# Two-layer transformer on one core: TensorE jobs given other places in the order of a batch

## Chip, core and metric

One core of a Trainium2 chip runs the whole program. The metric is the device time of one execution in microseconds (us), the median of several runs.

## What is computed

For each of 8 sequences of 512 tokens with width 128 (all matrices arrive in fp32):

```python
x = L0_attn_x
xn = _layernorm(x, axis=-1)
x = x + _L0_attn_ref(xn, gamma, w_qkv, w_out, pm_k, pm_v) + _L0_ffn_ref(xn, Wg, Wu, Wd, Wr, temperature)
xn = _layernorm(x, axis=-1)
x = x + _L1_attn_ref(xn, w_qkv, w_out) + _L1_ffn_ref(xn, Wg, bg, W1, b1, W2, b2)
```

Layer 0's attention has 16 heads of 64 in windows of 64 tokens, causal, with 16 persistent keys and values per head put ahead of each window. Its feed-forward part runs 8 gated experts (`silu(gate) * up`, then a down product), weighted by a routing that needs a small product (`x @ Wr`), a sigmoid and two exponentials. Layer 1's attention has 16 heads of 8 over all 512 tokens with rotary positions, and its feed-forward part has 8 GELU experts of which one is chosen per token.

## The kernel before

The order of the work is written out by hand, once per engine, in one program per engine (`block.tensor`, `block.scalar`, `block.gpsimd`, `block.vector`, `block.sync`). Engines meet only in counting semaphores. Seven PSUM banks are shared by all results of TensorE; `claims()` (lines 121 to 228) lists the jobs in TensorE's order, and `bank_plan()` gives each the bank that was claimed longest ago, with the semaphore that must have been reached before the bank may be written again (`claim` waits for it). So a job that is moved also changes which bank each later job gets, and what it waits for.

A batch `b` (one sequence) goes through these stages on TensorE, with work of batch `b+1` and `b-1` put between:

1. **Layer 0, half a = 0**: the scores of the persistent keys (`pm_scores`, lines 686 to 692: a product with `selpm` and one with `gpm`), from b = 1 on the turning of the last batch's attention output (`turn_out1`), four score tiles (L701, L705), experts 0 and 1 (`expert0`: a product that spreads the routing weight, `wb`, then `gate` and `up` of three products each, at L513 to L515), the softmax denominators (L718, L723), `down0(0)` (L529), the eight queries of half 1 (`queries`), expert 2, `spreads0` (L663: the inverse denominators spread over the rows), `rough0` (L555 to L569: rough scores whose maxima VectorE takes), `down0(1)`, `weighted_values0` (L674, L680), the turned maxima (`maxT`), expert 3, and down and output products.
2. **Half a = 1**: the same with experts 4 to 7, without queries and rough products, and with the first two queries of batch `b+1` ahead of `down0(7)`.
3. **Layer 1 up to the slots**: norm, turning, products for rotary positions, experts 0 to 5 of layer 1 (`hidden`), the rough products of the next batch.
4. **The slot loop** (lines 833 to 858), `SLOTS` = 69 slots. Slots 0 to 43 make one rough score job each (L797, L800), 11 per group of four heads. VectorE takes each job's maxima (L1421), and after 11 jobs splits them into two bf16 parts (L1427 to L1429). One slot later TensorE turns them (`maxT1`, in slots 11, 22, 33 and 44, L522), VectorE copies them (L1434), and SyncE stores and loads them as extra rows of the queries (L468, L470). From slot 19 on a scores job (L812) is made per slot, ScalarE takes its exponential (L976), GpSimd zeroes above the diagonal (L1067), and four times per group of heads `values_job` (L828) uses the result, the last time in slot 65. After two groups the sums are copied by ScalarE and turned (`o1`, slots 44 and 66).
5. **After the slots**: the values of half 0 of batch `b+1` (`values0`, four tiles of three products), and its turned routing weights (`turn_weights`, which waits for the last step of the routing, L1231).

In the slot loop of the kernel before, layer 1's experts 6 and 7 stand in slots 2 and 8 (`EXPERT_AT`), the turning of the next batch's normed input in slot 44 (`TURN_X`, `turn_x`), and its routing product in slot 46 (`TURN_Z`, `route_product`, L586). The routing's steps on VectorE (`route_zone`, then from `ROUTE_AT` = 52 on the others) are slotted in the same way, and ScalarE copies the turned input in slot `TURN_X`.

On VectorE, an expert of layer 0 is three elementwise passes (`glu_fn`, L1314, L1317, L1321); `maxima0` (L1145 to L1154) takes the maxima of the rough products; `normalize0` (L1329) scales a block of attention output; `split_h` (L1102, L1104, L1133) splits the next batch's turned input into the parts that its queries use, and `normalize` (L1409, L1413) finishes layer 1's attention.

Of the kernel before, what the change touches and what calls it, by code (L numbers as in the profile page):

```python
# [95 lines left out]
LOADED = 3  # L96
TURN_X, TURN_Z = 44, 46
TURN_MAX = 15
# [3 lines left out]

EXPERT_AT = {2: 6, 8: 7}

# [16 lines left out]
def claims():  # L121
# [41 lines left out]
    for b in range(BATCH):  # L163
        more = b + 1 < BATCH
        for a in range(2):
            add(b, ("pm_scores", a), "pm_probs", a + 1)
# [11 lines left out]
            expert(b, 4 * a + 2)  # L178
            spread_jobs(b, a)
            if a == 0:  # L180
                rough_jobs(b, 1)
            pv_jobs(b, a)
# [20 lines left out]
        for slot in range(SLOTS):  # L203
# [12 lines left out]
            if slot == TURN_Z and more:  # L216
                add(b + 1, "z", "route0", 1)
            for g in range(NG):
                if slot == maxima_slot(g) + MAX_TURN:
# [3 lines left out]
        if more:  # L223
            v_jobs(b + 1, 0, range(NT))
            add(b + 1, "wT", "wT_copied", 1)
# [27 lines left out]
def build(nc, ins, out):  # L253
    plan = PLAN
    with ExitStack() as ctx:
# [236 lines left out]
        def _(pe):  # L492
# [104 lines left out]
            def add_out1(up):  # L597
                pe.wait_ge(sem["ocT_copied"], up("ocT_copied", 1))
                add_product(ocT, wo1, False, True).then_inc(sem["out1_added"], 1)

            order = [job for job, _, _ in claims()]

# [26 lines left out]
            for b in range(BATCH):  # L629
# [54 lines left out]
                for a in range(2):  # L684

                    o = claim(("pm_scores", a))
                    if a == 0:
                        pe.wait_ge(sem["hT_copied"], up("hT_copied", 1))
                    pe.wait_ge(sem["maxT_copied"], up("maxT_copied", a + 1))
                    pe.matmul(o, selpm[:, :], gmT[:, :], start=True, stop=False, skip_group_check=True)  # L690
                    pe.matmul(o, gpm[:, P * a:P * (a + 1)], hT[:, :], start=False, stop=True, skip_group_check=True)\
                        .then_inc(sem["pm_scores"], 1)
                    if a == 0 and b:
                        turn_out1(up_last, claim_last)
# [36 lines left out]
                    if a == 0:  # L731
                        rough0(up, claim, 1)
                    down0(4 * a + 1)
                    weighted_values0(a)
# [98 lines left out]
                for slot in range(SLOTS):  # L833
# [14 lines left out]
                    if slot == TURN_Z and more:  # L848
                        route_product(up_next, claim_next)
                    for g in range(NG):  # L850
                        if slot == maxima_slot(g) + MAX_TURN:
# [16 lines left out]
        def _(scalar):  # L868
# [9 lines left out]
            def values0(b, a, tiles):  # L878
                for t in tiles:
                    copy(upto(b), v[:, t, :], bank(b, ("v", a, t)), "v_made", NT * a + t + 1, "v_copied")  # L880

            def route_tanh(up):
# [15 lines left out]
            for b in range(BATCH):  # L898
# [14 lines left out]
                for a in range(2):  # L913
                    scalar.wait_ge(sem["pm_scores"], up("pm_scores", a + 1))
                    scalar.activation(ppm[:, :], bank(b, ("pm_scores", a)), ACT.Exp).then_inc(sem["pm_probs"], 1)
                    if a == 0 and b:
                        copy(upto(b - 1), ocT, bank(b - 1, "ocT"), "ocT_made", 1, "ocT_copied")
# [13 lines left out]
                    if a == 0:  # L931
                        queries(b, 1, range(HH))
                    tanh0(4 * a + 2)
                    for t in range(NT):
                        spread0(a, t)
                    tanh0(4 * a + 3)
                    if a == 0:
# [23 lines left out]
                for slot in range(SLOTS):  # L961
# [112 lines left out]
        def _(dve):  # L1074
# [231 lines left out]
            for b in range(BATCH):  # L1306
# [28 lines left out]
                for a in range(2):  # L1335
# [211 lines left out]
```

## Time and profile before

| | |
|---|---|
| median of 3 runs | 1305.7 us (1305.48 to 1305.96) |
| the profiled execution's own time | 1303.87 us |
| its span, first to last instruction | 1302.1 us |
| mean granted TensorE clock | 0.979 |
| busy: TensorE products | 1149.8 us (88%) |
| busy: TensorE weight loads | 808.6 us (62%) |
| busy: VectorE | 840.6 us (65%) |
| busy: ScalarE | 548.0 us (42%) |
| busy: GpSimd | 303.3 us (23%) |

The span is what the profiler saw between the first and the last instruction of that one execution; its own time has 1.8 us more around it. Busy shares are means over stages that differ, and products are pipelined, so that a TensorE that is busy is not at its peak. A batch takes about 153 us: layer 0's half 0 of the third batch starts at 225 us, that of the fourth at 378 us.

### The profile page before, as it was taken

What the parts mean: (1) busy time and instruction counts of PE and PEld (TensorE: products, weight loads), DVE (VectorE), ACT (ScalarE), POOL (GpSimd) and SP (SyncE); (2) the same over time, 40 slices, a digit from 0 to 9 for tenths busy, and PEclk for the clock granted to TensorE, in tenths of its full rate; (3) what the DMA queues carried; (4) which work ended last, traced back from release to release, by engine and by line L of the source; (5) the groups of instructions that cost most, each with busy time, mean ns of one, the idle gap of its engine ahead of it and who ended that gap; (6) DMA issues with size and microseconds to landing.
All of it is one profiled execution on the core that took longest, in us unless ns stands there. A gap on an engine that the chain in (4) does not pass through costs nothing.

```text
span 1302.1 us, 26548 instructions
## 1 busy us (share of the span) xinstructions
PE 1149.8 (88%) x10585; PEld 808.6 (62%) x10672; DVE 840.6 (65%) x1895; ACT 548.0 (42%) x985; POOL 303.3 (23%) x615
## 2 busy tenths in 40 slices
PE   2579988999899989999889997999989998899887
PEld 2457764777557774577646774477745776467753
DVE  7764587547865487645875478664876459764563
ACT  0243336433463425633364333733356432653135
POOL 6121114220250203411052101512025110431113
PEclk9889999999999999999999999999999999999899
DMA  6000030002100030000300012000300003000030
GB/s 246 18 1 3 25 71 15 19 2 72 29 27 2 1 87 24 18 2 8 81 23 18 3 49 51 11 19 1 86 16 26 3 1 87 15 18 2 29 70 10
DMA packets 34634, 41.97 MB, mean 32 GB/s; under 512 B 3560, under 2 KB 29296, under 8 KB 34480
## 3 DMA queue, kind: packets, MB, share of 16 engines
q1 hardware_dynamic: 34512, 40.27, 11.6%
q8 instruction: 85, 1.39, 0.4%
q14 instruction: 37, 0.30, 0.1%
HBM read 25.06 MB, written 15.20 MB: 31 GB/s over the span
## 4 chain that ended last, share of the span: by engine, by line
PE 65%; DVE 21%; DMA 5%; ACT 4%; issue 4%; POOL 1%; SPq 0%; DVEq 0%; POOLq 0%; ACTq 0%
PE banks L529 10%; PE banks L513 6%; PE banks L514 6%; PE banks L515 6%; PE banks L828 5%; DVE mx L1421 5%; PE banks L680 4%; PE banks L800 4%; PE banks L705 4%; PE banks L812 3%; PE banks L522 3%; DMA KS<-scratch 3%; PE banks L723 2%; ACT big L976 2%; DMA scratch<-big 2%
## 5 line engine op out<-in xcount | busy, mean ns | idle before, releaser
L1421 DVE TENSOR_REDUCE mx<-banks 128x1 f32<-128x384 f32 (+3 forms) x352 | 205.5, 633 | 52.2 <-PE banks L800 50.6
L976 ACT ACTIVATE big<-banks 128x512 f32<-128x512 f32 (+1 forms) x352 | 177.2, 560 | 131.7 <-PE banks L812 129.4
L1067 POOL TENSOR_SCALAR_AFFINE_SELECT big<-big 128x128 f32<-128x128 f32 (+2 forms) x352 | 122.2, 347 | 454.7 <-ACT big L976 445.0
L871 ACT ACTIVATE big<-banks 128x512 f32<-128x512 f32 x192 | 114.7, 598 | 175.1 <-PE banks L515 160.4
L1049 POOL TENSOR_SCALAR_AFFINE_SELECT big<-big 64x512 f32<-64x512 f32 x128 | 83.7, 654 | 314.0 <-ACT big L923 299.7
L800 PE MATMUL banks<-KS,QS 96*128 96x384 bf16 (+3 forms) x512 | 120.9, 306 | 20.3 <-DMA KS<-scratch 11.3
L812 PE MATMUL banks<-QS,KS 98*128 98x256 bf16 (+3 forms) x512 | 115.5, 305 | 1.9 <-DMA QS<-mrows 1.4
L828 PE MATMUL banks<-big 128*32 128x512 f32 (+3 forms) x1024 | 97.4, 453 | 13.4 <-POOL big L1067 13.0
L1314 DVE SCALAR_TENSOR_TENSOR glu<-act,banks 128x512 f32<-128x512 f32 x64 | 43.9, 686 | 100.1 <-ACT act L905 98.5
L1329 DVE TENSOR_TENSOR oT<-banks,spread 128x512 f32<-128x512 f32 x64 | 44.3, 692 | 93.7 <-PE banks L529 64.2
L957 ACT ACTIVATE act<-banks,small 128x512 f32<-128x512 f32 x64 | 44.0, 688 | 143.4 <-PE banks L515 143.4
L905 ACT ACTIVATE act<-banks 128x512 f32<-128x512 f32 x64 | 38.3, 598 | 155.1 <-PE banks L515 155.1
L923 ACT ACTIVATE big<-banks 64x512 f32<-64x512 f32 x128 | 75.7, 591 | 13.2 <-PE banks L705 10.5
L529 PE MATMUL banks<-wd,glc 128*128 128x128 f32 x512 | 72.3, 284 | 6.4 <-DVE glc L1321 6.4
L797 PE MATMUL banks<-mask,identb 128*128 128x128 bf16 x384 | 75.5, 224 | 0.0
L529 PEld LDWEIGHTS banks<-wd,glc 128*128 128x128 f32 x512 | 63.3, 191 | 18.4 <-DVE glc L1321 12.5
L529 PEld LDWEIGHTS banks<-w,act 128*128 128x128 f32 x512 | 66.5, 192 | 6.7 <-ACT act L957 2.3
L812 PEld LDWEIGHTS banks<-QS,KS 98*128 98x128 bf16 x512 | 45.5, 100 | 38.6 <-issue 12.8
L529 PE MATMUL banks<-w,act 128*128 128x128 f32 x512 | 68.4, 276 | 0.0
L513 PE MATMUL banks<-hTs,aq 128*128 128x512 f32 x128 | 54.0, 422 | 15.2 <-DVE gpm L1285 15.2
L1138 DVE CAST big<-big 128x512 f16<-128x512 f32 x128 | 50.2, 425 | 25.9 <-ACT big L871 25.7
L705 PE MATMUL banks<-big,hT 128*64 128x512 f32 x256 | 65.6, 592 | 0.0
(233 smaller groups left out, 2321.2 us busy)
## 6 DMA issues: line engine op xcount, KB each, us to landing
scratch<-big SPq DMA_DIRECT2D x16, 384.0 KB, 2.6
QS<-scratch SPq DMA_DIRECT2D x32, 192.0 KB, 4.1
KS<-scratch SPq DMA_DIRECT2D x32, 192.0 KB, 4.9
scratch<-big SPq DMA_DIRECT2D x16, 256.0 KB, 2.2
xin<-in_x SPq DMA_DIRECT2D x8, 256.0 KB, 2.8
x<-in_x SPq DMA_DIRECT2D x8, 256.0 KB, 3.0
scratch<-big SPq DMA_DIRECT2D x16, 128.0 KB, 1.8
out<-hn SPq DMA_DIRECT2D x8, 256.0 KB, 2.5
```

The source lines that it names most:

```text
L513: pe.matmul(o, w[0], m[0], start=first, stop=False, skip_group_check=True)
L514: pe.matmul(o, w[1], m[0], start=False, stop=False, skip_group_check=True)
L529: mm = pe.matmul(ysum[:, P * t:P * (t + 1)], tokens[:, P * t:P * (t + 1)], w, start=(first and t == 0), stop=last, skip_group_check=True)
L705: mm = pe.matmul(o[SEG * w:SEG * (w + 1), :].rearrange("p (h q) -> p h q", h=HH), hT[:, k:k + SEG], q32[:, :, k:k + SEG], start=False, sto ...
L800: mm = pe.matmul(o[:, w * j:w * (j + 1)], QS[0:MROW, g % LOADED, h0 + j, P * t:P * (t + 1)], KS[0:MROW, g % LOADED, h0 + j, 0:w], start=Fa ...
L812: mm = pe.matmul(o[:, w * j:w * (j + 1)], KS[0:MROW + 2, g % LOADED, h0 + j, P * i:P * (i + 1)], QS[0:MROW + 2, g % LOADED, h0 + j, P * i: ...
L828: mm = pe.matmul(o[32 * h:32 * h + 32, P * i:S], v1[:, i, GH * g + h, :], ring[:, (NEJ * g + n) % RING, w * (h - h0):w * (h - h0 + 1)], st ...
L871: scalar.activation(dst, src, ACT.Copy).then_inc(sem[done], 1)
L976: scalar.activation(ring[:, m % RING, 0:w * k], bank(b, ("scores1", m))[:, 0:w * k], ACT.Exp)\
L1049: pool.affine_select(out=block_, in_=block_, compare_op=ALU.is_ge, fill=0.0, base=0, pattern=[[0, HH], [1, SEG]], channel_multiplier=-1).t ...
L1067: pool.affine_select(out=block_, in_=block_, compare_op=ALU.is_ge, fill=0.0, base=0, pattern=[[0, k], [1, P]], channel_multiplier=-1).then ...
L1421: dve.reduce_max(mx1[:, 0, t, h0:h0 + k], bank(b, ("rough1", slot))[:, 0:w * k].rearrange("p (h k) -> p h k", h=k), AX)\
```

## The change

Five things are given other places; no operation is added or taken away, and each instruction has the same shape as before.

- **Expert 2 of layer 0** goes behind the spreads and the rough products on TensorE. ScalarE takes its tanh after the four copies of the spreads, and VectorE its three passes after `maxima0(b, 1)`.
- **`split_h`** on VectorE goes from behind the last `normalize0` of half 1 to ahead of expert 6's passes.
- **Experts 6 and 7 of layer 1** go from slots 2 and 8 to slots 5 and 11, the second just ahead of the turned maxima.
- **The next batch's `turn_x` and `route_product`** go from slots 44 and 46 to slot 22, ahead of the turned maxima of that slot; ScalarE's copy and VectorE's `route_zone` go with them.
- **`pm_scores(0)`** of every batch but the first goes into slot 62 of the batch before, its exponential on ScalarE into slot 63, and **the first tile of `values0`** into slot 65, ahead of the turned sums.

```diff
-TURN_X, TURN_Z = 44, 46
+TURN_X, TURN_Z = 22, 22
+PM_AT = 62
...
-EXPERT_AT = {2: 6, 8: 7}
+EXPERT_AT = {5: 6, 11: 7}
...
-                    o = claim(("pm_scores", a))
...
-                    if a == 0 and b:
+                    if a or b == 0:
+                        pm_scores(up, claim, a)
+                    else:
                         turn_out1(up_last, claim_last)
...
-                    expert0(4 * a + 2)
-                    spreads0(a)
-                    if a == 0:
+                        spreads0(0)
                         rough0(up, claim, 1)
+                        expert0(2)
+                    else:
+                        expert0(6)
+                        spreads0(1)
...
+                    if slot == PM_AT and more:
+                        pm_scores(up_next, claim_next, 0)
+                    if slot == values_slot(NG - 1) and more:
+                        values0(up_next, claim_next, 0, range(1))
...
-                    values0(up_next, claim_next, 0, range(NT))
+                    values0(up_next, claim_next, 0, range(1, NT))
...
-                    tanh0(4 * a + 2)
+                    if a:
+                        tanh0(6)
                     for t in range(NT):
                         spread0(a, t)
+                    if a == 0:
+                        tanh0(2)
...
+                    if slot == PM_AT + 1 and more:
+                        pm_probs(b + 1, 0)
...
-                    glu_fn(4 * a + 2)
                     if a == 0:
                         maxima0(b, 1)
+                    elif more:
+                        split_h(up_next)
+                    glu_fn(4 * a + 2)
                     normalize0(a, 0)
...
-                    if a and more:
-                        split_h(up_next)
                     glu_fn(4 * a + 3)
```

The list in `claims()` is changed in the same way. Line numbers below L600 move by 8 and later ones by up to 28 in the new kernel.

TensorE, half 0 of layer 0, behind the last query: `wT,selw` and the rows with `xTs` are expert 2, `rd,selr` the spreads, and `gpm,hT` to `hT,big` the rough products. Before:

```order
L636 MATMUL banks<-wT,selw 128x512
L513 MATMUL banks<-xTs,wg 128x512
L514 MATMUL banks<-xTs,wg 128x512
L515 MATMUL banks<-xTs,wg 128x512
L513 MATMUL banks<-xTs,wu 128x512
L514 MATMUL banks<-xTs,wu 128x512
L515 MATMUL banks<-xTs,wu 128x512
L663 MATMUL banks<-rd,selr 128x128 x16
L555 MATMUL banks<-gpm,hT 128x128 x4
L561 MATMUL banks<-mask,identb 64x512 x2
L569 MATMUL banks<-hT,big 64x64 x16
```

And now:

```order
L680 MATMUL banks<-rd,selr 128x128 x16
L563 MATMUL banks<-gpm,hT 128x128 x4
L569 MATMUL banks<-mask,identb 64x512 x2
L577 MATMUL banks<-hT,big 64x64 x16
L569 MATMUL banks<-mask,identb 64x512 x2
L577 MATMUL banks<-hT,big 64x64 x16
L569 MATMUL banks<-mask,identb 64x512 x2
L577 MATMUL banks<-hT,big 64x64 x16
L569 MATMUL banks<-mask,identb 64x512 x2
L577 MATMUL banks<-hT,big 64x64 x16
L653 MATMUL banks<-wT,selw 128x512
L513 MATMUL banks<-xTs,wg 128x512
```

The spreads now follow the queries at once, and expert 2 comes after the last rough product.

VectorE, half 1 of layer 0, from the inverse denominators (`rd`) on; `glu` and `glc` are an expert's passes, `hTs` and `hT` the split. Before:

```order
L1343 RECIPROCAL rd<-banks 128x128
L1314 SCALAR_TENSOR_TENSOR glu<-act,banks 128x512
L1317 TENSOR_TENSOR glu<-glu,banks 128x512
L1321 TENSOR_TENSOR glc<-glu,banks 128x512
L1329 TENSOR_TENSOR oT<-banks,spread 128x512 x4
L1102 CAST hTs<-hT 128x512
L1104 TENSOR_TENSOR hTs<-hT,hTs 128x512
L1133 CAST hT<-hT 128x512
```

And now:

```order
L1371 RECIPROCAL rd<-banks 128x128
L1130 CAST hTs<-hT 128x512
L1132 TENSOR_TENSOR hTs<-hT,hTs 128x512
L1161 CAST hT<-hT 128x512
L1342 SCALAR_TENSOR_TENSOR glu<-act,banks 128x512
L1345 TENSOR_TENSOR glu<-glu,banks 128x512
L1349 TENSOR_TENSOR glc<-glu,banks 128x512
L1357 TENSOR_TENSOR oT<-banks,spread 128x512 x4
```

The three instructions of the split moved from behind the four normalizations to ahead of expert 6.

TensorE, the end of the slot loop in the new kernel: `small,oT` turns the sums, `gmT,selpm` and `hT,gpm` are the persistent scores, `wv,hTs` the first tile of values.

```order
L842 MATMUL banks<-big 32x384 x4
L614 MATMUL banks<-gmT,selpm 128x512
L615 MATMUL banks<-hT,gpm 128x512
L842 MATMUL banks<-big 32x256 x4
L842 MATMUL banks<-big 32x128 x4
L521 MATMUL banks<-wv,hTs 128x512
L522 MATMUL banks<-wv,hTs 128x512
L523 MATMUL banks<-wv,hTs 128x512
L530 MATMUL banks<-small,oT 128x128 x4
```

Before, the three value products of the last tiles and the turned sums followed each other with nothing between, and the persistent scores came after the turned weights.

## Rows read from the trace of the kernel before

**Rows 1.** Waits of TensorE by releaser: us in total, times, longest us.
```profile
PE banks L522 <- DVE mpx L1429: 23.5, 16, 1.6
...
PE banks L555 <- DVE glc L1321: 9.0, 8, 1.1
...
PE banks L529 <- DVE glc L1321: 6.4, 8, 0.9
```

**Rows 2.** Timeline, half 0: start, us, engine, line, [idle before <- releaser].
```profile
245.59 1.17 PE L663 MATMUL banks<-rd,selr 32*128 32x128 f32 x32
...
246.78 2.06 ACT L871 ACTIVATE spread<-banks 128x512 f32<-128x512 f32 x4 [1.18 <-PE banks L663]
...
247.89 0.40 PE L555 MATMUL banks<-gpm,hT 128*128 128x128 f16 x4 [1.12 <-DVE glc L1321]
...
249.04 2.48 DVE L1149 TENSOR_REDUCE mx<-banks 128x8 f32<-128x512 f32 x4
...
250.21 1.16 PE L529 MATMUL banks<-wd,glc 128*128 128x128 f32 x8
```

**Rows 3.** Timeline, half 1, from the inverse denominators to `down0(7)`.
```profile
279.50 0.95 DVE L1343 RECIPROCAL rd<-banks 128x128 f32<-128x128 f32 x1
...
280.77 0.69 DVE L1314 SCALAR_TENSOR_TENSOR glu<-act,banks 128x512 f32<-128x512 f32 x1 [0.32 <-ACT act L905]
...
283.03 0.31 PEld L674 LDWEIGHTS banks<-ppm,pmv 32*128 32x128 f32 x8 [0.22 <-DVE glc L1321]
...
292.96 0.42 DVE L1102 CAST hTs<-hT 128x512 fp32r<-128x512 f32 x1
...
294.35 0.68 DVE L1314 SCALAR_TENSOR_TENSOR glu<-act,banks 128x512 f32<-128x512 f32 x1
...
296.61 1.16 PE L529 MATMUL banks<-wd,glc 128*128 128x128 f32 x8 [0.79 <-DVE glc L1321]
```

**Rows 4.** Timeline, slot 22 and its turned maxima.
```profile
186.80 0.38 PE L812 MATMUL banks<-QS,KS 98*128 98x512 bf16 x1
188.77 0.38 PE L522 MATMUL banks<-identb,mpx 128*128 128x128 bf16 x4 [1.59 <-DVE mpx L1429]
```

**Rows 5.** Timeline, slots 44 to 47.
```profile
206.57 0.60 PE L522 MATMUL banks<-small,xn 128*128 128x128 f32 x4
...
207.21 0.60 ACT L871 ACTIVATE xT<-banks 128x512 f32<-128x512 f32 x1
...
207.33 0.63 PE L522 MATMUL banks<-small,oT 128*128 128x128 f32 x4 [0.15 <-ACT oT L871]
...
208.34 0.95 PE L586 MATMUL banks<-small,xT 128*128 128x8 f32 x8
209.16 0.32 PE L812 MATMUL banks<-QS,KS 98*128 98x384 bf16 x1
```

**Rows 6.** Timeline, slot 64 to the turned output of the last batch.
```profile
219.37 1.09 PE L828 MATMUL banks<-big 128*32 128x256 f32 x16 [0.29 <-POOL big L1067]
221.27 0.63 PE L522 MATMUL banks<-small,oT 128*128 128x128 f32 x4 [0.81 <-ACT oT L871]
...
223.96 0.19 DVE L1231 TENSOR_TENSOR wpx<-rt,wpx 128x32 bf16<-128x32 f32 x1
...
224.58 0.49 DVE L1413 TENSOR_TENSOR spread<-banks,rdn 128x128 f32<-128x128 f32 x2
...
225.00 1.02 PE L691 MATMUL banks<-hT,gpm 128*128 128x512 f32 x2
...
225.85 0.60 PE L522 MATMUL banks<-small,spread 128*128 128x128 f32 x4
```

**Rows 7.** Groups of instructions by line, VectorE: count | busy us, mean ns.
```profile
L1179 DVE TENSOR_SCALAR rt<-rt 128x32 f32<-128x32 f32 x8 | 2.1, 257 | 0.3
L1228 DVE CAST wpx<-rt 128x32 bf16<-128x32 f32 x8 | 7.0, 870 | 0.3
L1152 DVE CAST mpx<-mx 128x32 bf16<-128x32 f32 x16 | 2.9, 181 | 0.5
```

More of the change, by code:

```diff
@@ L165, in claims @@
         for a in range(2):
-            add(b, ("pm_scores", a), "pm_probs", a + 1)
-            if a == 0 and b:
+            if a or b == 0:
+                add(b, ("pm_scores", a), "pm_probs", a + 1)
+            else:
                 add(b - 1, "ocT", "ocT_copied", 1)
@@ L177, in claims @@
                 q_jobs(b, 1, range(HH))
-            expert(b, 4 * a + 2)
-            spread_jobs(b, a)
-            if a == 0:
+                spread_jobs(b, a)
                 rough_jobs(b, 1)
+                expert(b, 2)
+            else:
+                expert(b, 6)
+                spread_jobs(b, a)
             pv_jobs(b, a)
@@ L217, in claims @@
                 add(b + 1, "z", "route0", 1)
+            if slot == PM_AT and more:
+                add(b + 1, ("pm_scores", 0), "pm_probs", 1)
+            if slot == values_slot(NG - 1) and more:
+                v_jobs(b + 1, 0, range(1))
             for g in range(NG):
@@ L223, in claims @@
         if more:
-            v_jobs(b + 1, 0, range(NT))
+            v_jobs(b + 1, 0, range(1, NT))
             add(b + 1, "wT", "wT_copied", 1)
@@ L599, in add_out1, with pm_scores @@
                 add_product(ocT, wo1, False, True).then_inc(sem["out1_added"], 1)
+            def pm_scores(up, claim, a):
+                o = claim(("pm_scores", a))
+                if a == 0:
+                    pe.wait_ge(sem["hT_copied"], up("hT_copied", 1))
+                pe.wait_ge(sem["maxT_copied"], up("maxT_copied", a + 1))
+                pe.matmul(o, selpm[:, :], gmT[:, :], start=True, stop=False, skip_group_check=True)
+                pe.matmul(o, gpm[:, P * a:P * (a + 1)], hT[:, :], start=False, stop=True, skip_group_check=True)\
+                    .then_inc(sem["pm_scores"], 1)
             order = [job for job, _, _ in claims()]
@@ L684, in _ @@
                 for a in range(2):
-                    o = claim(("pm_scores", a))
[L687 to L693, printed above, removed]
+                    if a or b == 0:
+                        pm_scores(up, claim, a)
+                    else:
                         turn_out1(up_last, claim_last)
@@ L728, in _ @@
                         queries(up, claim, 1, range(HH))
-                    expert0(4 * a + 2)
-                    spreads0(a)
-                    if a == 0:
+                        spreads0(0)
                         rough0(up, claim, 1)
+                        expert0(2)
+                    else:
+                        expert0(6)
+                        spreads0(1)
                     down0(4 * a + 1)
@@ L849, in _ @@
                         route_product(up_next, claim_next)
+                    if slot == PM_AT and more:
+                        pm_scores(up_next, claim_next, 0)
+                    if slot == values_slot(NG - 1) and more:
+                        values0(up_next, claim_next, 0, range(1))
                     for g in range(NG):
@@ L880, in values0, with pm_probs @@
                     copy(upto(b), v[:, t, :], bank(b, ("v", a, t)), "v_made", NT * a + t + 1, "v_copied")
+            def pm_probs(b, a):
+                up = upto(b)
+                scalar.wait_ge(sem["pm_scores"], up("pm_scores", a + 1))
+                scalar.activation(ppm[:, :], bank(b, ("pm_scores", a)), ACT.Exp).then_inc(sem["pm_probs"], 1)
             def route_tanh(up):
@@ L913, in _ @@
                 for a in range(2):
-                    scalar.wait_ge(sem["pm_scores"], up("pm_scores", a + 1))
-                    scalar.activation(ppm[:, :], bank(b, ("pm_scores", a)), ACT.Exp).then_inc(sem["pm_probs"], 1)
-                    if a == 0 and b:
+                    if a or b == 0:
+                        pm_probs(b, a)
+                    else:
                         copy(upto(b - 1), ocT, bank(b - 1, "ocT"), "ocT_made", 1, "ocT_copied")
@@ L932, in _ @@
                         queries(b, 1, range(HH))
-                    tanh0(4 * a + 2)
+                    if a:
+                        tanh0(6)
                     for t in range(NT):
                         spread0(a, t)
+                    if a == 0:
+                        tanh0(2)
                     tanh0(4 * a + 3)
```

## The prediction, written before the changed kernel ran

> **What bounds the kernel now.** I read the list of waits by releaser first, then the timeline of one whole batch (the third, 172 to 325 us), engine by engine. TensorE is busy for 88% of the span, so only a few of its waits are left, and the list names them [rows 1]. It waits 1.12 us in each batch at L555, the first rough product of half 0, for expert 2's last pass on VectorE; 0.8 us at L529 for expert 7's last pass; and 1.47 us, twice a batch, at the turned maxima of slots 11 and 22 [rows 1, 4]. Everywhere else in layer 0 TensorE goes from one product to the next, so there a job that leaves its queue is worth its own length. In the slots the reader should see that the bound changes: up to slot 22 VectorE's maxima are the bound, behind it TensorE, ScalarE and GpSimd hand each job on, and at the end of the loop VectorE's routing steps run until just before TensorE asks for them [rows 6].
>
> The sum is made against the profiled execution, 1303.87 us (its span of 1302.1 us and 1.8 us around it). That is 1.8 us below the median of the runs, 1305.7 us, and I carry the difference over.
>
> **Expert 2 behind the rough products, 8 times.** The wait at L555 arises since the bank of the first rough product was held by expert 2's routing weights, and VectorE needs three passes to free it [rows 2]. In the new order that bank was held by a query that ScalarE copied long before. What can be late next is the copying of the spreads: rough tiles 2 and 3 and expert 2's first two banks wait for ScalarE's four copies. These end 3.25 us after the spreads begin (246.78 + 2.06 - 245.59), and expert 2's second bank is asked for about 1.0 (spreads) + 2.32 (rough products, 247.89 to 250.21) = 3.3 us after it, plus the first product. That fits, with some 0.2 us to spare. The four output blocks of `weighted_values0` wait for the rough maxima, which end 3.63 us after the first rough product begins (249.04 + 2.48 - 247.89) [rows 2]; TensorE gets there after 2.32 us, all of expert 2 and a down product of 1.1 us, so later. Expert 2's passes now end later, but their reader `down0(2)` comes only behind `weighted_values0` and expert 3. So the wait goes: **-9.0 us** (bounds: -4, if the copies are 0.6 us late; -10.5, if the gap before the weight loads goes too).
>
> **`split_h` ahead of expert 6, 7 times.** The split takes 294.35 - 292.96 = 1.39 us. Behind the last normalization it is in front of expert 7's passes, for which TensorE waits 0.79 us [rows 3]. Gone, that is 7 x 0.8 = **-5.6 us**. In its new place VectorE has finished the inverse denominators at 280.45 and begins expert 6 at 280.77: only 0.32 us of cover. So expert 6's passes come 1.39 - 0.32 = 1.07 us later, and what waits for them is not `down0(6)`, far behind, but the banks: three of the four output blocks of `weighted_values0(1)` take the banks of expert 6. The weight load at L674 waits for that pass already, by 0.22 us [rows 3], so there is no slack, and the delay is TensorE's: 7 x 1.07 = **+7.5 us**. The pair costs **+1.9 us** (bounds: -5.6, if the banks are free in time; +7.5, if the wait for expert 7 stays).
>
> **Experts 6 and 7 in slots 5 and 11.** Each is some 1.9 us of TensorE with its down product, in a stretch where VectorE's eleven maxima decide. Expert 7 now fills the wait ahead of slot 11's turned maxima, 1.47 us on average [rows 1]; but what ended that wait was VectorE, which starts no sooner. **Nothing**; the wait just shows less.
>
> **Input turn and routing product in slot 22, 7 times.** TensorE is free at 187.02 (186.80 and the 0.22 us of that job) and the turned maxima are due at 188.77, so 1.75 us can be filled [rows 4]. The new work is a chain over two engines: the turn until ScalarE's copy can begin 0.64 us (206.57 to 207.21), the copy 0.60, back to TensorE 0.15, and the product 0.82 us (208.34 to 209.16) [rows 5]: 2.2 us. It ends 0.46 us late, and from slot 23 on TensorE passes that on: **+0.46 us** a batch. VectorE gets `route_zone`, three small steps of 0.25 us [rows 7], which fit in its waits for TensorE there. At the old place only the product comes off TensorE's path, **-0.82 us**; the turn stood in a wait for ScalarE's copy of the sums, which stays [rows 5].
>
> **Persistent scores and first values in the tail, 7 times.** `pm_scores` takes TensorE about 1.07 us (225.00 to 225.85 [rows 6] and 0.22 for its first, short product). In slot 62 it finds 0.29 us of waiting [rows 6], so the last two value jobs come 0.78 us later. The first value tile (0.70 us) fits into the 0.81 us before the turned sums, for nothing. So these are turned at 221.27 + 0.46 - 0.82 + 0.78 = 221.69. From there to the turned output of the last batch it was 4.58 us (225.85 - 221.27), and without both jobs it is 2.81: 224.50. But that turn also waits for VectorE, which ends the routing at 224.15 and the normalization at 225.07 [rows 6]. Both move with the slots, by 0.46 - 0.82 = -0.36 us, to 224.71, and the turn to 224.8. So a batch gains 225.85 - 224.8 = 1.05 us from slot 22 to here, 7 x 1.05 = **-7.4 us** (bounds -12.7 and 0).
>
> **Sum**: -9.0 + 1.9 - 7.4 = -14.5 us: 1289.4 us for a profiled execution and **1291 us** for the median.
>
> **A rule against the change.** The same small cast takes 870 ns in the routing, while GpSimd clears buffers beside it, and 181 ns in the maxima [rows 7]. The Trainium skill ("SBUF — State Buffer", section "SBUF: two separate sides") says that VectorE and GpSimd share one port pair as an exclusive lock, held for a whole instruction. The casts' row agrees with that. `route_zone` moves to slot 23, beside GpSimd's selects; but L1179 takes 257 ns where it stands now, between such selects too [rows 7], so I add nothing for it.
>
> **Rivals.**
> - **More is won** (chance 0.15). Slot 22 costs nothing, and VectorE is not late at the end of the batch: 221.27 - 0.82 + 0.78 + 2.81 = 224.04, so -1.81 us a batch. -9.0 + 1.9 - 12.7 gives 1286 us. For it: VectorE is the bound around slot 22 and may absorb the delay. Against it: the normalization ends at 225.07 [rows 6] and nothing shortens it.
> - **The tail gives it back** (0.2). The routing product's 0.82 us is hidden anyway, since the first scores job of the last group waits for maxima that are stored and loaded by DMA. Then the tail is 0.46 us late instead of 0.36 early, the turn comes at 225.62, and a batch gains 0.23 us: -9.0 + 1.9 - 1.6 gives 1297 us.
> - **VectorE becomes the bound behind slot 22; slower** (0.05). If each of `route_zone`'s three steps is held as the cast is (0.69 us more, [rows 7]), VectorE loses 3 x 0.25 + 2.1 = 2.8 us in slot 23, while TensorE waits for its maxima to free banks. From 2.1 us a batch on the change is a loss; 2.8 us gives -14.5 + 7 x 2.8 = +5.1, 1311 us. The rule of "SBUF — State Buffer" above would lead here. L1179's 257 ns speaks against it.
>
> Forecast 0.55; the rivals 0.15, 0.2 and 0.05; and 0.05 for ends near the kernel before, for instance where expert 2's wait only moves to the spreads' copies: 0.03 of it within 0.2%, about what a measurement of this kernel can tell from no change, and 0.01 on each side. That makes faster 0.91, same 0.03, slower 0.06. The range of 1283 to 1299 us takes in both faster rivals and the likelier parts of the bounds.
>
> **What the profile would show.** Right: no wait at the first rough product; a wait of about 1 us at L691 (the old L674) for expert 6's pass; none before `down0(7)`; turned maxima of slot 22 about 0.4 us later behind the group's first job; a wait for the normalization at the turned output. Wrong: rough tiles or expert 2 waiting for the spreads' copies, VectorE's maxima of group 2 without gaps, or the last group's first scores job waiting for its rows.

## The result, and the profile after

The changed kernel takes **1281.4 us** (median of 4 runs, 1280.1 to 1283.5) beside 1305.6 us (1301.4 to 1306.0) for the kernel before in the same comparison: ratio 0.982, 95% interval 0.980 to 0.983. The gain of 24 us is well above the forecast of 14.5 us, and the time lies 1.6 us below the range. The profiled execution took 1283.5 us with a span of 1281.7 us and a mean granted clock of 0.977.

List of waits of the changed kernel by releaser (us in total, times, longest us), with lines that answer to [rows 1]:

```profile
PE banks L530 <- DVE mpx L1457: 7.4, 9, 1.4
PE banks L691 <- DVE glc L1349: 6.7, 7, 1.0
...
PE banks L594 <- ACT xT L889: 6.2, 8, 0.8
...
PE banks L530 <- DVE spread L1441: 3.8, 8, 1.1
...
PE banks L537 <- DVE glc L1349: 0.9, 1, 0.9
```

The wait at the first rough product (now L563) is gone. The waits at the turned maxima (now L530) fell from 23.5 to 7.4 us, and the one before `down0(7)` (now L537) from 6.4 to the 0.9 us of the last batch, which has no split. New are 6.7 us at L691, for expert 6's pass, and 6.2 us at the routing product, for ScalarE's copy.

Timeline of the changed kernel on TensorE, the third batch's half 0 from the spreads on, against [rows 2]:

```profile
242.39 1.17 PE L680 MATMUL banks<-rd,selr 32*128 32x128 f32 x32
243.50 0.40 PE L563 MATMUL banks<-gpm,hT 128*128 128x128 f16 x4
...
245.86 0.58 PE L521 MATMUL banks<-xTs,wg 128*128 128x512 f32 x1
...
247.44 1.05 PE L537 MATMUL banks<-wd,glc 128*128 128x128 f32 x8
248.43 1.14 PE L691 MATMUL banks<-ppm,pmv 32*128 32x512 f32 x8
```

There is no bracket in this stretch: the rough products follow the spreads, and expert 2 and the next down product follow them, without a wait for a copy of the spreads. Half 1 of the same batch, against [rows 3] (of VectorE and TensorE):

```profile
276.63 0.95 DVE L1371 RECIPROCAL rd<-banks 128x128 f32<-128x128 f32 x1
277.50 0.36 DVE L1130 CAST hTs<-hT 128x512 fp32r<-128x512 f32 x1
...
278.84 0.68 DVE L1342 SCALAR_TENSOR_TENSOR glu<-act,banks 128x512 f32<-128x512 f32 x1
...
283.30 0.69 DVE L1357 TENSOR_TENSOR oT<-banks,spread 128x512 f32<-128x512 f32 x1 [2.27 <-PE banks L697]
```

```profile
281.09 1.14 PE L691 MATMUL banks<-ppm,pmv 32*128 32x512 f32 x8 [0.96 <-DVE glc L1349]
...
293.31 0.39 PE L523 MATMUL banks<-hTs,aq 128*128 128x512 f32 x1
293.54 1.05 PE L537 MATMUL banks<-wd,glc 128*128 128x128 f32 x8
294.35 0.48 PE L521 MATMUL banks<-hTs,aq 128*128 128x512 f32 x1
```

The split stands ahead of expert 6's passes and TensorE waits 0.96 us for the last of them; `down0(7)` no longer waits. VectorE, which had no slack ahead of expert 6, has 2.27 us of it right behind.

**Where the time went.** I took distances in each batch from the start of one job to the start of a later one on TensorE, which no modelled end touches: the first score tile of half 0 and of half 1 (`QS,neg`), the turn of the routing that opens layer 1 (`small,rt`), the first slot's first product, the turned maxima of slots 11, 22, 33 and 44, and the next batch's first score tile. The first two columns are the sums of the first seven batches in the profiled executions, the others are the second batch, in which the clock was full in the slots in both.

| from, to | before, 7 batches | after | before, batch 2 | after |
|---|---|---|---|---|
| half 0 to half 1 | 288.2 | 280.2 | 41.27 | 39.96 |
| half 1 to layer 1 | 269.2 | 267.0 | 38.44 | 38.14 |
| layer 1 to the first slot | 132.5 | 136.2 | 19.42 | 19.25 |
| first slot to slot 11's turn | 59.4 | 55.5 | 8.49 | 7.98 |
| slot 11's to slot 22's | 54.3 | 58.1 | 7.75 | 8.27 |
| slot 22's to slot 33's | 73.2 | 71.2 | 9.61 | 9.90 |
| slot 33's to slot 44's | 66.0 | 66.0 | 9.43 | 9.42 |
| slot 44's to the next batch | 130.2 | 121.1 | 18.60 | 17.19 |

The seven batches gave 17.5 us; the last batch gave 1.7 up to slot 44, and 1.2 lie before the first and behind that point: 20.4 us between the two spans. The medians are 24.2 us apart; the profiled execution of before was 1.7 us below its median and that of after 2.1 above.

**The granted clock** explains the rows that don't fit. In the kernel before, four of the first seven batches take 11.05 to 11.15 us from slot 22's turn to slot 33's, and three 9.6. The two turns of one of the four, and the stretches behind them by windows (us, busy time of PE, PEld, DVE, ACT and POOL with counts, then PEclk, DMA share, GB/s):

```profile
485.92 0.38 PE L522 MATMUL banks<-identb,mpx 128*128 128x128 bf16 x4 [1.38 <-DVE mpx L1429]
...
493.68 0.38 PE L522 MATMUL banks<-identb,mpx 128*128 128x128 bf16 x4 [1.59 <-DVE mpx L1429]
```

```profile
486.00:494.00 8.00, 6.22 (x55) 4.14 (x55) 7.80 (x17) 2.18 (x4) 1.17 (x4) 1.00 0.02 6
494.00:498.00 4.00, 4.00 (x24) 1.63 (x22) 2.52 (x5) 1.47 (x3) 0.88 (x3) 0.57 0.02 4
498.00:502.00 4.00, 4.00 (x43) 2.04 (x39) 2.96 (x6) 2.68 (x6) 1.74 (x4) 1.00 0.24 71
```

TensorE waits 1.38 us ahead of slot 11's turn and 1.59 us ahead of slot 22's. In the 8 us from 486, which hold the second of these waits, it was busy for 6.22 us; in the next 4 us it is granted 0.57 of full speed, most of the time the lower of its two levels, 1.2 GHz. That costs the batch 1.45 us. The same happens in layer 1 ahead of the slots, where a batch of the kernel before takes 18.3 to 18.4 us or, with the fall, 19.3 to 19.4 us (clock 0.54 at 306 to 309 us, in its second batch). Of the first seven batches of the kernel before, two have the fall in layer 1 (the first and the second), four in the slots, and one, the fifth, in neither. The fifth takes 20.36 us in layer 1 all the same, since the first slot's product waits for its keys there:

```profile
786.21 0.39 PE L800 MATMUL banks<-KS,QS 96*128 96x128 bf16 x4 [3.44 <-DMA KS<-scratch]
```

The Trainium skill ("TensorE: Matmul & The Clock Gate", Part 1, "The HAM clock gate") says that the throttled state is the default and that activity releases it; the trace agrees in so far as the fall in the slots follows waits and the level is half. After the change one batch of seven has it in slots 22 to 33 (4 x 1.50 us before, 1 x 1.97 us now: 4.0 us won), but all seven in layer 1, five more than before (3.7 us lost there by the table; the fifth batch takes 20.36 us with the fall as without it). In this profiled execution the one pays for the other.

### The profile page after: what moved, and what is told of

Read it like the earlier page. It is cut to its first block, busy times and chain, and to the rows that moved or that the text cites. A ratio compares the mean times of both kernels' runs of the same rounds, so it can differ in the third digit from the quotient of the medians.

```text
span 1281.7 us, 26540 instructions
## 1 busy us (share of the span) xinstructions
PE 1150.0 (90%) x10577; PEld 814.0 (64%) x10672; DVE 837.8 (65%) x1895; ACT 547.9 (43%) x985; POOL 304.7 (24%) x615
## 4 chain that ended last, share of the span: by engine, by line
PE 59%; DVE 25%; DMA 5%; ACT 5%; issue 4%; SPq 0%; POOL 0%; DVEq 0%; POOLq 0%; ACTq 0%
PE banks L537 11%; PE banks L521 6%; PE banks L522 6%; PE banks L523 6%; DVE mx L1449 5%; PE banks L697 5%; PE banks L826 3%; PE banks L842 3%; PE banks L814 3%; PE banks L530 3%; PE banks L717 3%; DMA KS<-scratch 2%; ACT big L946 2%; PE banks L691 1%; PE banks L735 1%
## 5 line engine op out<-in xcount | busy, mean ns | idle before, releaser
L814 PE MATMUL banks<-KS,QS 96*128 96x384 bf16 (+3 forms) x512 | 118.3, 302 | 20.6 <-DMA KS<-scratch 13.4
L826 PE MATMUL banks<-QS,KS 98*128 98x256 bf16 (+3 forms) x512 | 112.7, 301 | 3.6 <-DMA QS<-mrows 3.2
L842 PE MATMUL banks<-big 128*32 128x512 f32 (+3 forms) x1024 | 94.1, 444 | 10.9 <-POOL big L1095 10.9
L537 PE MATMUL banks<-wd,glc 128*128 128x128 f32 x512 | 70.8, 281 | 0.9 <-DVE glc L1349 0.9
L537 PEld LDWEIGHTS banks<-wd,glc 128*128 128x128 f32 x512 | 64.5, 191 | 10.8 <-DVE glc L1349 3.8
L537 PEld LDWEIGHTS banks<-w,act 128*128 128x128 f32 x512 | 66.6, 192 | 6.8 <-ACT act L983 2.3
L537 PE MATMUL banks<-w,act 128*128 128x128 f32 x512 | 68.5, 277 | 0.0
```

What stands on the lines that cost most here:

```text
L537: mm = pe.matmul(ysum[:, P * t:P * (t + 1)], tokens[:, P * t:P * (t + 1)], w, start=(first and t == 0), stop=last, skip_group_check=True)
L814: mm = pe.matmul(o[:, w * j:w * (j + 1)], QS[0:MROW, g % LOADED, h0 + j, P * t:P * (t + 1)], KS[0:MROW, g % LOADED, h0 + j, 0:w], start=Fa ...
L826: mm = pe.matmul(o[:, w * j:w * (j + 1)], KS[0:MROW + 2, g % LOADED, h0 + j, P * i:P * (i + 1)], QS[0:MROW + 2, g % LOADED, h0 + j, P * i: ...
L842: mm = pe.matmul(o[32 * h:32 * h + 32, P * i:S], v1[:, i, GH * g + h, :], ring[:, (NEJ * g + n) % RING, w * (h - h0):w * (h - h0 + 1)], st ...
```

## The experiments

Each was timed in three rounds against the kernel before on the same chip. "Distances" are those of the table above. The kernel before measured 1306.4 us beside experiments 1 to 4, 1305.8 beside 5 to 8, 1306.4 beside 9 to 11 and 1305.4 beside 12.

**1. The change once more**, unedited, with three of its parts alone beside it.

> The changed kernel again, as the measure for its parts. Theory A (the parts add up; each is worth what its own place in the trace shows): 1281 to 1284 us, 21 to 24 us less than the kernel before on the same chip. Theory B (a good part of the gain is chance, from where TensorE's lower clock or a late DMA falls): the gain differs from the first measurement by more than 2 us.

Measured: 1283.8 us against 1306.4 us, ratio 0.982 [0.979, 0.985]. The gain is about 23 us in two comparisons. The profiled execution again had one batch of seven with a low clock in slots 22 to 33, and two more, the third and the fifth, with one between the first slot and slot 22.

**2. Expert 2 behind the rough products alone**: of the diff shown only these moves, on TensorE, ScalarE and VectorE alike.

```diff
-                    expert0(4 * a + 2)
-                    spreads0(a)
                     if a == 0:
+                        spreads0(0)
                         rough0(up, claim, 1)
+                        expert0(2)
+                    else:
+                        expert0(6)
+                        spreads0(1)
```

> The kernel before with expert 2 behind the spreads and rough products, and nothing else. Theory A: the wait at the first rough product goes, 1.3 us in each of the batches 1 to 7 and 0.1 us in batch 0, in all 9.2 us less. Theory B: under 7 us, since part of the 9.2 us came from other parts of the change.

Measured: 1296.1 us, ratio 0.992 [0.989, 0.995], -10.2 us. Half 0 to half 1 takes 39.97 us instead of 41.27 in six batches; the first batch gains only 0.2 us between these two profiles, and the clock hides the rest: in the kernel before it was full from 74.16 us, 0.1 us behind that batch's start, and here from 76.67, 3.0 us behind. Experiment 5, with the old order and a clock that is low until 75.81, takes 41.68 us there against 40.43 here. So the wait is worth some 1.3 us in the first batch too, and 8 x 1.3 us is near the 10.2 measured. The other distances stay, but for the batches in which the clock falls.

**3. `split_h` ahead of expert 6 alone.**

```diff
                         queries16(up, 1, range(HH))
+                    if a and more:
+                        split_h(up_next)
                     glu_fn(4 * a + 2)
...
-                    if a and more:
-                        split_h(up_next)
                     glu_fn(4 * a + 3)
```

> The kernel before with the split ahead of expert 6's passes, and nothing else. As predicted: 0.27 us more per batch, 1.9 us in all. Theory A (the wait it removes was worth more than its idle time, since the idle time counts from the modelled end of the product before): +0.94 us at the banks of the output blocks and -1.2 us behind them, so 0.3 us less per batch, 2 us in all.

Measured: 1306.1 us, ratio 0.9992 [0.997, 1.001]. The distance from half 1 to layer 1 is 38.14 us instead of 38.44, the same 0.30 us a batch as in the whole change: neither the forecast's loss of 0.27 nor the full gain of the wait. The weighted values start 16.30 us behind the half's first score tile instead of 15.38: +0.92 for the banks, as forecast (1.07). So the wait that went was worth 0.30 + 0.92 = 1.22 us and not 0.79. The time shows none of the 2 us, and its interval, -3.4 to +1.2 us, could not settle it: in this profile six of the seven batches had the low clock in slots 22 to 33, two more than before.

**4. The tail alone**, with all other parts of the change undone.

```diff
+PM_AT = 62
...
+                    if slot == PM_AT and more:
+                        pm_scores(up_next, claim_next, 0)
+                    if slot == values_slot(NG - 1) and more:
+                        values0(up_next, claim_next, 0, range(1))
...
-                    values0(up_next, claim_next, 0, range(NT))
+                    values0(up_next, claim_next, 0, range(1, NT))
```

> The kernel before with the persistent scores in slot 62 and the first value tile in slot 65, and nothing else. By the prediction's working: the two last value jobs 0.78 us later, the first tile free, and the turned output 0.1 us behind VectorE's normalization, 0.7 us less per batch, 4.8 us in all. If VectorE's routing is not what bounds there: 225.85 - (221.27 + 0.78 + 2.81) = 1.0 us per batch, 7 us in all.

Measured: 1302.8 us, ratio 0.997 [0.995, 0.999], about -4 us. From slot 44's turn to the next batch it takes 17.98 us instead of 18.60, -0.62. In batches whose clock does not fall in the slots the turned sums come 0.6 us later (49.33 us behind the first slot instead of 48.75), and the jobs behind them make up for it.

**5. Experts 6 and 7 of layer 1 alone**, the step that the forecast put at nothing.

```diff
-EXPERT_AT = {2: 6, 8: 7}
+EXPERT_AT = {5: 6, 11: 7}
```

> The kernel before with layer 1's experts 6 and 7 in slots 5 and 11, and nothing else. As predicted: nothing, since VectorE's maxima are the bound. Theory A (TensorE delivered the last two rough jobs of the first group late): the turned maxima of slot 11 come 0.5 us earlier in batches 0 to 6 and 1.0 us in the last one, and slot 22 keeps it, 4.5 us less in all.

Measured: **1297.9 us, ratio 0.993 [0.991, 0.995], -8 us by the medians and -9.5 by the ratio**. The turn of slot 11 comes 7.5 to 8.2 us behind the first slot instead of 8.49, and no batch has a low clock in slots 22 to 33. VectorE in the kernel before shows why; the row is the maxima of the first group of the second batch:

```profile
326.74 5.04 DVE L1421 TENSOR_REDUCE mx<-banks 128x4 f32<-128x512 f32 x9
331.94 1.29 DVE L1421 TENSOR_REDUCE mx<-banks 128x1 f32<-128x512 f32 x2 [0.15 <-PE banks L800]
```

And with both experts moved:

```profile
325.16 6.13 DVE L1421 TENSOR_REDUCE mx<-banks 128x4 f32<-128x512 f32 x11
```

Before, VectorE stands still ahead of its last two maxima: TensorE, with two experts in the group's first nine slots, delivers those products late. The forecast took VectorE as the bound since its maxima filled the stretch, and 0.15 us of idle time looks like nothing; but the turn stands at 8.48 to 8.50 us behind the first slot in all seven batches, while VectorE begins the group's maxima anywhere from 0.49 to 1.23 us behind it. A time that does not move with its supposed bound belongs to another. With the experts moved the eleven run as one, and the turn moves with VectorE: it began at 0.50 us and the turn came at 7.51 in one batch, 1.12 and 8.02 in a second, 1.30 and 8.21 in a third.

The clock over the stretches that answer to those above, in the same batch:

```profile
484.00:492.00 8.00, 5.85 (x53) 4.03 (x52) 7.80 (x17) 2.55 (x5) 1.17 (x4) 1.00 0.02 6
492.00:496.00 4.00, 4.00 (x37) 1.74 (x35) 3.36 (x7) 2.99 (x7) 1.97 (x6) 1.00 0.02 4
```

TensorE was busy for less of the 8 us ahead than in the kernel before (5.85 against 6.22 us), and the clock did not fall; so the busy time of this stretch does not tell the two apart. Nor is slot 22's wait filled here. It is 1.58 or 1.59 us in five of the seven batches, as in the second:

```profile
339.82 0.38 PE L522 MATMUL banks<-identb,mpx 128*128 128x128 bf16 x4 [1.58 <-DVE mpx L1429]
```

Slot 11's wait is what became shorter, from 1.38 us to 0.4 to 1.1.

**6. The input turn and the routing product in slot 22, alone.**

```diff
-TURN_X, TURN_Z = 44, 46
+TURN_X, TURN_Z = 22, 22
```

> The kernel before with the input turn and the routing product in slot 22, and nothing else. By the prediction's working: slot 22's turned maxima 0.46 us later, the tail 0.82 us shorter, 0.36 us less per batch, 2.5 us in all. Rival (the product in the tail is hidden by the wait for the stored maxima): 0.46 us more per batch, 3 us more in all.

Measured: 1302.9 us, ratio 0.998 [0.997, 0.999], -2.6 us by the ratio. Slot 22's turn comes 0.51 us later (forecast 0.46), and slot 33's another 0.3 us. One batch of seven has the low clock in slots 22 to 33, another behind slot 44. In the changed kernel the place looks so, on TensorE:

```profile
186.08 0.60 PE L530 MATMUL banks<-small,xn 128*128 128x128 f32 x4
187.46 1.03 PE L594 MATMUL banks<-small,xT 128*128 128x8 f32 x8 [0.78 <-ACT xT L889]
188.35 0.38 PE L530 MATMUL banks<-identb,mpx 128*128 128x128 bf16 x4
```

and on VectorE:

```profile
188.77 0.41 DVE L1462 COPY glc<-banks 8x512 bf16<-8x512 bf16 x1 [0.68 <-PE banks L530]
189.11 0.68 DVE L1449 TENSOR_REDUCE mx<-banks 128x2 f32<-128x512 f32 x1
189.71 0.24 DVE L1206 TENSOR_SCALAR rt<-banks,small 128x32 f32<-128x32 f32 x1
189.99 0.18 DVE L1207 TENSOR_SCALAR rt<-rt 128x32 f32<-128x32 f32 x1
190.20 0.19 DVE L1208 SCALAR_TENSOR_TENSOR rt<-rt 128x32 f32<-128x32 f32 x1
190.43 3.36 DVE L1449 TENSOR_REDUCE mx<-banks 128x2 f32<-128x512 f32 x6
```

The serial chain of turn, copy and product is the one that was forecast, and VectorE now waits for the turn. `route_zone`'s three steps then stand between two maxima, 0.72 us from 189.71 to 190.43. Before, VectorE had waited 0.57 us in this part of the group, which now is used up, as are the 0.68 us for which it waits for the late turn; 0.3 us reach slot 33's turn. This part is read from the rows; no run moved `route_zone` alone.

**7. The change with the split behind expert 6's passes.** The banks get their pass in time, and expert 7's pass does not wait for the split either.

```diff
-                    elif more:
-                        split_h(up_next)
                     glu_fn(4 * a + 2)
+                    if a and more:
+                        split_h(up_next)
```

> The changed kernel with the split behind expert 6's passes instead of ahead of them, where VectorE waits over 2 us for the first output block. Theory A (the banks of expert 6 hold up the output blocks): 0.94 us less per batch than the changed kernel, 6.6 us in all, 1275 us. Rival (something else holds them up, such as the spreads' copies): as the changed kernel.

Measured: **1273.4 us, ratio 0.975 [0.973, 0.977]**. The weighted values are back at 15.37 us, and from half 1 to layer 1 it is 37.21 us, 1.23 less than before and 0.93 less than in the whole change, as the first theory said. That is 6.5 us in seven batches; the times of the two kernels are some 10 us apart, and the profile of experiment 1 has three falls of the clock in the slots where this one has none. VectorE:

```profile
277.49 0.69 DVE L1349 TENSOR_TENSOR glc<-glu,banks 128x512 f32<-128x512 f32 x1
278.10 0.42 DVE L1130 CAST hTs<-hT 128x512 fp32r<-128x512 f32 x1
278.55 0.69 DVE L1132 TENSOR_TENSOR hTs<-hT,hTs 128x512 fp32r<-128x512 f32 x1
279.16 0.42 DVE L1161 CAST hT<-hT 128x512 f16<-128x512 f32 x1
280.45 0.69 DVE L1357 TENSOR_TENSOR oT<-banks,spread 128x512 f32<-128x512 f32 x1 [0.86 <-PE banks L697]
```

The split now fills the wait for the first weighted values, with 0.86 us to spare.

**8. The change with the routing product in slot 32.**

```diff
-TURN_X, TURN_Z = 22, 22
+TURN_X, TURN_Z = 22, 32
```

> The changed kernel with the routing product in slot 32 instead of 22 (the input turn stays in 22), ahead of the wait for the last group's queries and keys. Theory A (ScalarE's copy and the product delay the turned maxima of slot 22): slot 22's turned maxima 0.5 us earlier, the product hidden in the DMA wait of slot 33, 3.5 us less than the changed kernel. Rival (the DMA of slot 33 is what counts, and it is started by a scores job that comes no sooner): no difference.

Measured: 1280.0 us, ratio 0.980 [0.978, 0.981]. Slot 22's turn comes 15.70 us behind the first slot instead of 16.2, as the first theory said, but the product is not hidden: slot 33's to slot 44's takes 9.98 instead of 9.42, a cost of 0.56 us. Some 0.2 us a batch reach the next batch, so neither theory had the whole. `route_zone` moved with the product, and slots 22 to 33 take 9.6 to 9.75 us in every batch.

**9. Both mended**: the edits of experiments 7 and 8 together.

> The whole change with both of its misplaced pieces moved: split_h behind expert 6's passes, and the routing product at slot 32 instead of 22. Split behind expert 6 alone stood 33 us below the kernel before, the product at slot 32 alone 26 us, the whole change 23 us. Theory A (the two act on different waits, the banks of weighted_values0 and the turned maxima of slot 22): the 9 us of the split stay, and of the product's move the 0.2 to 0.3 us a batch that reached the next batch's scores is added: 1.5 to 2 us more, about 1271.5 us. Rival (the product's move only paid since the chip's clock happened to stay up in its run, and in the slots it is given back by slot 44): the same as the split alone, 1273 to 1275 us.

Measured: **1270.5 us (1269.5 to 1276.4), ratio 0.974 [0.972, 0.977]**, the lowest median of all, at what the first theory said. Four of seven batches take 52.0 to 52.1 us from the first slot to the next batch in this profile. Its interval overlaps that of experiment 7, so the step of 1 to 3 us between them is not shown by the times.

**10. Expert 7 alone in slot 11.**

```diff
-EXPERT_AT = {2: 6, 8: 7}
+EXPERT_AT = {2: 6, 11: 7}
```

> The kernel before with one edit: expert 7 in slot 11 instead of slot 8; expert 6 stays in slot 2. Theory A (the turned maxima of slot 11 come late since TensorE delivers the last rough products of that group late, with two experts ahead of them): the expert that leaves the group's first half takes its 1.9 us from ahead of those products, so the turn comes at 7.5 to 8.1 us behind the first slot instead of 8.49, the wait ahead of it is filled, and no batch shows a low clock in slots 22 to 33: most of the 8 to 9.5 us of the pair of moves, 1297 to 1300 us. Rival (it was the move of expert 6 from slot 2 to 5 that let VectorE start its maxima sooner): the turn stays at 8.4 to 8.5 us and the time within 2 us of the kernel before, or of 6 us if only the clock is won.

Measured: 1302.3 us, ratio 0.996 [0.995, 0.998], which neither theory had. The turn of slot 11 is at 8.23 us, 0.26 earlier, and four of seven batches have the low clock. VectorE's maxima:

```profile
324.75 1.89 DVE L1421 TENSOR_REDUCE mx<-banks 128x4 f32<-128x512 f32 x3
327.37 4.34 DVE L1421 TENSOR_REDUCE mx<-banks 128x1 f32<-128x384 f32 x8 [0.74 <-PE banks L800]
```

The last two products are early now, but VectorE starves for 0.74 us behind its third maximum: expert 6 in slot 2 holds up the next product. My theory had only the last products in it, and fell short.

**11. The whole change with experts 6 and 7 back in slots 2 and 8.**

> The whole change with experts 6 and 7 back in slots 2 and 8. Theory A: slot 11's turn goes back to about 8.5 us behind the first slot (from 8.0), and where TensorE stands still ahead of it the clock falls again in part of the batches, 1.45 us each: 4 to 10 us slower than the whole change, 1288 to 1294 us. Rival (the low clock came from the wait at slot 22, which the turn and the product there fill whatever the experts do): only the 0.5 us a batch, so no more than 4 us slower, 1285 to 1288 us, with the granted clock at 1.00 in slots 22 to 33 of every batch.

Measured: 1291.2 us, ratio 0.989 [0.987, 0.991], 7.4 us above the whole change's median of 1283.8. Slot 11's turn is back at 8.48 to 8.49 us in each of the first seven batches, and slots 22 to 33 take 11.55 and 13.08 us in two of seven.

**12. Expert 6 alone in slot 5.**

```diff
-EXPERT_AT = {2: 6, 8: 7}
+EXPERT_AT = {5: 6, 8: 7}
```

> The kernel before with one edit: expert 6 in slot 5 instead of slot 2; expert 7 stays in slot 8. With expert 7 alone moved, the turn of slot 11 came at 8.23 us behind the first slot: the last rough products were early, but VectorE stood still for 0.74 us behind its third maximum, for the product that stands behind expert 6. Theory A, mended (the last product of the group has both experts ahead of it as before, so TensorE delivers it as late as before; the pause behind the third maximum goes, but it was not the last one to end): the turn stays at 8.4 to 8.5 us in every batch and the clock falls in part of them, so the time is within 2 us of the kernel before. Rival (it is each expert's own pause that counts, and they add up): the turn at about 8.0 us and 3 to 5 us less, 1301 to 1303 us.

Measured: 1306.3 us against 1305.4 us, ratio 1.001 [0.9996, 1.003]. The turn stays at 8.48 to 8.49 us in the first seven batches, as the mended theory said, and five of them have the low clock in slots 22 to 33. VectorE's wait has moved back to the last two maxima:

```profile
325.85 4.94 DVE L1421 TENSOR_REDUCE mx<-banks 128x4 f32<-128x512 f32 x9
331.33 1.29 DVE L1421 TENSOR_REDUCE mx<-banks 128x1 f32<-128x512 f32 x2 [0.55 <-PE banks L800]
```

So the two moves are worth more together than the sum of each alone: expert 6 nothing, expert 7 a gain of 4 to 5 us, both 8 to 9.5 us. There are two places in the group where VectorE can starve, and one that is left gives back part of what the other brings.

## Why the prediction was right or wrong

**Faster: right. The size: wrong, by two steps of the sum and by something that no step held.**

- **Expert 2 (-9.0 us)**: right in mechanism and size, -9.3 us in the profile (seven batches less 8.0, and 1.3 in the last), -10.2 us alone. The first batch's part of this is only 0.14 us because the clock was low at the start of its half 0 in the later profile (full from 76.92 us, against 74.16 before). No wait moved to the spreads' copies.
- **`split_h` (+1.9 us)**: the term of the sum for expert 7's wait, 0.8 us a batch, was mis-sized. The banks cost 0.92 us, near the 1.07 of the forecast, but the wait that went gave 1.22 and not 0.79. TensorE's idle time counts from the modelled end of the last product. The weight load of the same job, which could not run ahead either, shows the whole of it in the trace of before:

```profile
296.60 0.97 PEld L529 LDWEIGHTS banks<-wd,glc 128*128 128x128 f32 x8 [1.23 <-DVE glc L1321]
```

  So the pair was worth -2 us instead of +1.9. The same holds for expert 2: its weight loads waited 1.3 us, and a batch gained 1.31.
- **Experts 6 and 7 ("Nothing")**: this is the step that failed outright. That "what ended that wait was VectorE, which starts no sooner" held only for the last link. VectorE was itself waiting for TensorE, once behind expert 6 and once behind expert 7 (experiments 5, 10, 12). Moving both gave 0.5 us a batch up to slot 11, and with it came fewer falls of the clock in slots 22 to 33: 7.4 us in all by experiment 11, 8 to 9.5 alone.
- **Slot 22 (+0.46 us)**: +0.53 for the chain, as worked out, and +0.29 for `route_zone`, which I said would fit in VectorE's waits; its 0.72 us are longer than the wait of 0.57 us there.
- **Tail**: from slot 44 to the next batch -1.41 us a batch. The forecast had -1.05 for slots 22 to the turned output, with +0.46 in it, so -1.51 for this part. The new wait for the normalization is there (L530 <- L1441): 0.40 us in the batch of [rows 6] and in each of the six others, 2.8 of the 3.8 us; the 1.1 of the last batch stood there before.
- **The rule on the shared port** did not matter here: the three steps took 0.24, 0.18 and 0.19 us with GpSimd's selects beside them, so the rival that rested on it fell. But the reason that I gave against it was misread. The 257 ns of L1179 [rows 7] are a mean of seven steps of 0.18 us, with no work of GpSimd beside them, and one of 0.79 us beside a clearing of a buffer (least, median and longest in ns):

```profile
L1179 DVE TENSOR_SCALAR rt<-rt x8: 181/181/786, 61.1 to 1130.3; 128x32 f32<-128x32 f32 x8
```

  The Trainium skill ("SBUF — State Buffer", section "SBUF: two separate sides") has the lock only for a VectorE operation in a 2-port mode, or for one with two SBUF inputs against a GpSimd operation that reads SBUF; the prediction left this condition out. Which of these forms the slow steps are, no run here shows.
- **The rivals**: the one in which the tail gives it back fell too. "More is won" had the better number for a wrong reason.
- **The clock** stood in no step. I read [rows 1] for waits and the mean clock of 0.979 as a constant; that the waits of 1.38 and 1.59 us at slots 11 and 22 were followed by a stretch at the lower level in four of seven batches was in the trace.

How the fall depends on the waits, counted over the first seven batches of the profiles: the six kernels in which the pair of experts and the turns stand as before or only one expert is moved (before, experiments 2, 3, 4, 10, 12) have it in 25 of 42 batches; the two with only the turn and product in slot 22 (6, 11) in 3 of 14; the six with both experts moved (the change, experiments 1, 5, 7, 8, 9) in 2 of 42. Two more falls stand between the first slot and slot 22, both in the profile of experiment 1. In these profiles, moving both experts goes with far fewer falls in the slots, and experiments 5 and 11 show its gain in the time. The counts are not independent trials, though: in experiment 3 the six falls come in six batches running, 153.6 us apart. And which property of the waits decides is not shown: experiment 5 shortened slot 11's wait and left slot 22's, experiments 6 and 11 did the opposite, and both had fewer falls. Open is also what decides about the fall in layer 1, which costs the changed kernel some 0.9 us in six of seven batches; no experiment touched that stage.

## What to carry to other kernels

Where the bound seems to be an engine with hardly a gap, look whether its end moves with its start from batch to batch; if the end stands still, the tiny gap left is the bound, and it may have a second one behind it. Price a wait of TensorE by the idle time of its weight load, and check it from start to start. Where the clock falls behind waits, as it did here behind 1.4 and 1.6 us, moving free work into them can be worth more than their length, so such waits come first, though never for a chain over two engines that is longer than the wait.

## What the runs showed of the hardware

The granted clock fell to its lower level for part of a 4 us stretch (0.57 granted) right behind a wait of 1.38 us and one of 1.59 us that end 7.8 us apart. That cost 1.45 us, in four batches of the kernel before and not in three others whose turns at slots 11 and 22 stand at the same distances within 0.02 us. Small gains can drown in this: experiment 3 was 0.30 us faster in each batch up to layer 1, and with two more such falls in its profile no faster in the end. So a gain below 3 us in this kernel is read from the distances inside a batch and not from the total.
